# A transformer block with 42 row tiles ahead instead of 38, one catch-up burst instead of two, and three query loads issued by ACT

## The diff under test

There are 42 row tiles ahead of the first column tile instead of 38, and the four extra tiles come behind the first burst alone instead of the first two. The transposes of the first unit's maxima stand behind tile 37 instead of tile 35. Of the six loads of the first queries, SyncE issues the three of the first half of the heads; ACT issues the other three, ahead of its activation of the latents' second half, after it has waited for the queries' low part and for the clearing of the stack.

```diff
--- before.py
+++ after.py
@@ -63,8 +63,8 @@
 BURSTS = TT
 MAX_TILES = (TT // IB) * GH * IB
 
-AHEAD = MAX_TILES + 6
-CATCH_UP = 2
+AHEAD = MAX_TILES + 10
+CATCH_UP = 1
 
 WD_AT = (2, 5) + tuple(BURSTS * e + 4 for e in range(1, EXPERTS - 1))
 
@@ -470,10 +470,10 @@
             return ROW_BANK[n % len(ROW_BANK)]
 
 
-        def load_group(eng, g, which, loaded=None, tokens=slice(0, TOKENS)):
+        def load_group(eng, g, which, loaded=None, tokens=slice(0, TOKENS), halves=range(2)):
             sources = (qT_hi, qT_lo, qT_hi) if which == "q" else (kT_hi, kT_hi, kT_lo)
             stack = (qs if which == "q" else ks)[:, g]
-            for half in range(2):
+            for half in halves:
                 rows = slice(HALF * (g % 2) + BLOCK * half, HALF * (g % 2) + BLOCK * (half + 1))
                 for part in range(3):
                     at = HALF * half + DH * part
@@ -597,7 +597,7 @@
             sp.wait_ge(k1_lo_done, 1)
             load_group(sp, 0, "k", first_k_loaded, first_half)
             sp.wait_ge(q1_lo_done, 1)
-            load_group(sp, 0, "q", first_q_loaded, first_half)
+            load_group(sp, 0, "q", first_q_loaded, first_half, [0])
             sp.wait_ge(k1_lo_done, 3)
             load_group(sp, 0, "k", k_loaded[0], second_half)
             sp.wait_ge(q1_lo_done, 3)
@@ -953,6 +953,9 @@
             latent_hi(0)
             qk_his(0)
             xT_his(T_PROJECT, 1)
+            act.wait_ge(q1_lo_done, 1)
+            act.wait_ge(q_cleared, 1)
+            load_group(act, 0, "q", first_q_loaded, slice(0, NB), [1])
             latent_hi(1)
             values_out(0)
             qk_his(1)
@@ -1322,7 +1325,7 @@
                     pe.wait_ge(v1_done, 4)
                     pe.wait_ge(v_ones_done, 1)
                 row_tile(n)
-                if n == MAX_TILES + 3:
+                if n == MAX_TILES + 5:
                     maxima(0)
             row = AHEAD
             for n in range(UNITS * BURSTS):
```

## The program it belongs to

```python
def _L1_attn_ref(x, Wq, bq, Wl, bl, Wk, bk, Wv, bv, Wo, bo):
    q = (x @ Wq + bq).reshape(B, S, H, Dh)
    latent = x @ Wl + bl
    k = (latent @ Wk + bk).reshape(B, S, H, Dh)
    v = (latent @ Wv + bv).reshape(B, S, H, Dh)
    scores = jnp.einsum('bihd,bjhd->bhij', q, k) * SCALE
    attn = jax.nn.softmax(scores, axis=-1)
    out = jnp.einsum('bhij,bjhd->bihd', attn, v).reshape(B, S, D)
    out = out @ Wo + bo
    return out
...
x = L0_attn_x
x = x + _L0_attn_ref(_layernorm(x, axis=-1), ...)
x = x + _L0_ffn_ref(_layernorm(x, axis=-1), ...)
x = x + _L1_attn_ref(_layernorm(x, axis=-1), ...)
x = x + _L1_ffn_ref(_layernorm(x, axis=-1), ...)
```

## The kernel as it stood

| | |
|---|---|
| Time, median of 3 runs | 500.81 us (500.4 to 505.63) |
| Profiled execution | 500.33 us |
| Span of its slowest core | 498.6 us (all cores 496.3 to 498.6) |
| Busy: PE, DVE, ACT, POOL | 431.7, 346.1, 264.9, 153.3 us |
| Row maxima on DVE (L1649) | 256, busy 154.7 us |
| Exponentials on ACT (L997) | 256, busy 131.4 us |
| Row tiles on PE (L1229) | 256, busy 93.0 us |
| Column tiles on PE (L1291) | 256, busy 77.0 us |
| Granted clock, 152.9 to 155.8 us | 0.87 |
| ACT's activation of the second half of the latents (L933) | starts at 152.92 us |

### Its profile

One profiled execution on the slowest core, in us unless ns is written; L12 is line 12 of the kernel. 1 busy time (PEld: TensorE's weight loads), 2 busy tenths in 40 slices (PEclk: granted clock), 3 DMA queues, 4 the chain that ended last, 5 costly groups with the idle time before them and its releaser, 6 DMA issues.

```text
span 498.6 us, 6924 instructions; the slowest of 8 cores (496.3 to 498.6 us)
## 1 busy us (share of the span) xinstructions
PE 431.7 (87%) x2588; PEld 199.8 (40%) x2588; DVE 346.1 (69%) x678; ACT 264.9 (53%) x470; POOL 153.3 (31%) x153
## 2 busy tenths in 40 slices
PE   1699699786587879988889888899898999999997
PEld 1348548365343211222222222223254655566656
DVE  5743748537885989999999999963474873444435
ACT  2664272744543215888887888897824323222240
POOL 3997538960413000020201102020032233222330
PEclk9989889978567755999999999999998999999999
DMA  7991000001001241000000000000000000000002
GB/s 217 303 244 46 0 2 1 0 1 42 1 7 33 76 103 38 23 2 22 1 24 2 23 22 1 24 2 2 1 0 1 1 0 1 0 3 1 0 1 84
DMA packets 16595, 16.92 MB, mean 34 GB/s; under 512 B 2865, under 2 KB 15026, under 8 KB 16562
## 3 DMA queue, kind: packets, MB, share of 16 engines
q1 hardware_dynamic: 16538, 16.47, 12.0%
q10 hardware_dynamic: 24, 0.02, 0.0%
HBM read 12.16 MB, written 1.05 MB: 26 GB/s over the span
## 4 chain that ended last, share of the span: by engine, by line
PE 45%; DVE 37%; ACT 6%; POOL 6%; issue 3%; DMA 1%; SPq 0%; ACTq 0%; DVEq 0%; POOLq 0%
PE bank L1055 29%; DVE row_max L1649 23%; PE bank L1229 4%; ACT r L997 3%; DVE r L1446 3%; PE bank L1303 2%; PE bank L1069 2%; PE bank L1291 2%; DVE r L1567 2%; POOL rstd L723 1%; PE bank L1313 1%; DVE xT L1466 1%; DVE bn L1427 1%; POOL k_stack L763 1%; POOL x_tok L758 1%
## 5 line engine op out<-in xcount | busy, mean ns | idle before, releaser
L1649 DVE TENSOR_REDUCE row_max<-bank 128x1 f32<-128x512 f32 x256 | 154.7, 678 | 5.3 <-PE bank L1229 5.3
L997 ACT ACTIVATE r<-bank 128x512 f32<-128x512 f32 x256 | 131.4, 607 | 25.3 <-PE bank L1291 25.2
L1229 PE MATMUL bank<-k_stack,q_stack 64*128 64x512 f16 x256 | 93.0, 426 | 7.8 <-DVE row_max L1649 3.8
L1291 PE MATMUL bank<-q_stack,k_stack 64*128 64x512 f16 x256 | 77.0, 393 | 13.5 <-ACT r L997 6.4
L1303 PE MATMUL bank<-r 128*32 128x512 f32 x512 | 69.6, 616 | 2.3 <-ACT r L997 1.3
L819 POOL TENSOR_TENSOR r<-r 128x512 f16<-128x512 f32 x32 | 37.5, 1175 | 78.7 <-ACT r L1017 78.7
L1010 ACT ACTIVATE r<-bank 128x512 f32<-128x512 f32 x32 | 19.0, 597 | 77.1 <-PE bank L1055 77.1
L1721 DVE TENSOR_TENSOR r<-r,bank 128x512 f32<-128x512 f32 x32 | 21.8, 685 | 46.2 <-PE bank L1055 45.0
L1291 PEld LDWEIGHTS bank<-q_stack,k_stack 64*128 64x128 f16 x256 | 18.2, 94 | 86.4 <-ACT r L997 67.6
L1055 PE MATMUL bank<-xT,wg_hi 128*128 128x512 f16 x128 | 44.2, 387 | 1.4 <-DVE xT L1466 1.1
L1055 PE MATMUL bank<-xT,wu_hi 128*128 128x512 f16 x128 | 43.5, 381 | 0.0
(11 more groups left out here) (224 smaller groups left out, 711.8 us busy)
## 6 DMA issues: line engine op xcount, KB each, us to landing
k_stack<-in_L_ffn_Wg_dram SPq DMA_DIRECT2D x1, 2048.0 KB, 10.6
q_stack<-in_L_ffn_Wu_dram SPq DMA_DIRECT2D x1, 2048.0 KB, 18.9
q_stack<-r SPq DMA_DIRECT2D x18, 64.0 KB, 2.3
k_stack<-r SPq DMA_DIRECT2D x18, 64.0 KB, 2.3
x_tok<-in_L_attn_x_dram SPq DMA_DIRECT2D x4, 256.0 KB, 3.9
wd_hi<-in_L_attn_w_dram SPq DMA_DIRECT2D x1, 1024.0 KB, 10.1
wd_lo<-in_L_attn_w_dram SPq DMA_DIRECT2D x1, 1024.0 KB, 13.4
r<-in_L_ffn_Wd_dram SPq DMA_DIRECT2D x4, 256.0 KB, 2.8
```

The source lines that it names most:

```text
L997: act.activation(probs[:, tile % P_SLOTS, :], col_bank((exp_done, tile + 1))[:], ACT.Exp, scale=SCALE).then_inc(exp_done, 1)
L1229: pe.matmul(bank[row_bank_of(n)][:], qs[rows, g, hh % PH, it * P:(it + 1) * P], ks[rows, g, hh % PH, jb * NB:(jb + 1) * NB], start=True, s ...
L1291: pe.matmul(col_bank((exp_done, tile + 1))[:], ks[rows, g, hh % PH, jt * P:(jt + 1) * P], qs[rows, g, hh % PH, ib * NB:(ib + 1) * NB], sta ...
L1649: dve.tensor_reduce(row_max[:, u % 2, it, hh, jb:jb + 1], bank[row_bank_of(n)][:], AX_X, ALU.max)\
```

## Measured

The edit saved 0.73% of the run time.

The kernel after takes 498.56 us in the median; against the kernel before, which took 501.42 us in the same comparison, the ratio is 0.9927 (95% interval 0.9900 to 0.9954), about 3.7 us of 501.4. The ratio leaves out disturbed executions that the medians hold, so it is the better number. In a second comparison the same two kernels gave 0.9936 (0.9919 to 0.9952), about 3.2 us of 503.7.

What follows compares the result with a forecast made beforehand. The prediction took VectorE's row maxima, from 204.5 to 322 us, to set the end. Savings of 1.3 (wait), 1.2 (hole) and 0.7 (clock) summed to 3.2 us, giving 497.6 us, range 494.8 to 500.2.

Steps and rivals of the forecast that it cites:

- VectorE sets the end here, so a microsecond saved ahead of it is saved for good: From 204.5 to 322 us row maxima fill 116.81 of 117.5 us; VectorE idle time removed ahead comes off the whole.
- The wait shrinks by 1.3 us: Before the first row tile TensorE idles 2.95 us for query loads; issuing three from ACT was to save 1.3 us.
- Even odds that the clock holds, 1.5 us if it does: Behind the query wait TensorE runs at 0.50 until 161.8; about even odds of another 1.5 us, counted as 0.7 us.
- Of the hole's 1.83 us some 0.6 stay, and behind it nothing changes: VectorE's idle 1.83 us around the first maxima shrinks to some 0.6, gaining 1.2 us; TensorE stays at 0.50 to 199.
- The rival: TensorE stays at 0.50 four bursts more, 0.7 us VectorE idle in each, ACT's issues delay latents: 502 us; no separate chance.

## Afterwards

### Why the prediction was right, and which of its terms were off

**The outcome and its cause.** The kernel became 3.7 us faster (ratio 0.9927, 0.9900 to 0.9954; 3.2 us in a second comparison), and 497.6 us had been forecast, with a range of 494.8 to 500.2, against a median of 498.56. The cause is time saved in two places ahead of the stretch that VectorE's row maxima fill. Query loads issued by two engines instead of one, and so landing earlier, shorten the way from the end of the latents' matmuls to the first unit's maxima by 4.2 us in the median core (28.05 to 23.84): 2.2 us are wait (3.47 to 1.28), 2.0 are TensorE's clock, which no longer falls over the wait. The longer lead, 42 row tiles ahead of the first column tile instead of 38, shortens the way to the second unit's maxima by 1.4 us (23.39 to 21.99). Each does so alone as well: the loads alone gave 4.2 us in that stretch and a ratio of 0.9981 (0.9950 to 1.0012), the lead alone 1.4 us and 0.9967 (0.9937 to 0.9996). These stretches are the firm part. In the time the two alone add up to 2.6 us, and the interval of the loads alone takes in no change; their effect shows in the median core, 494.5 us against 496.9 on average over ten and 23 executions.

**"VectorE sets the end here, so a microsecond saved ahead of it is saved for good": right up to VectorE's end, not beyond.** From the second unit's maxima to the last row maximum it is 127.3 us on every core of every kernel traced. Behind it, before, 167.2 to 167.5 us followed on all cores; after, 166.0 to 168.8, in the median core 1.0 us more than before. There a dip of TensorE's clock comes out longer on some cores and not at all on one, which takes back up to 1.5 us or adds as much. The lead alone moved it (165.9 to 168.3 us), the loads alone hardly (167.2 to 167.8).

**"The wait shrinks by 1.3 us": mis-sized, it was 2.2.** It was read from the slowest core, which waited 2.95 us, the shortest wait of the eight; that core's wait shrank by 1.8 (to 1.17). The others waited 2.99 to 4.18, longest where the key loads had held SyncE for 4.4 to 4.9 us instead of 3.8. The way it works was as said: ACT's three issues overlap SyncE's three, and the latents' activation was not held up by them: it starts 0.04 us behind the latents' end on all eight cores, before and after.

**"Even odds that the clock holds, 1.5 us if it does": the mechanism held, the size was 2.0.** At even odds the sum carried 0.7 us for it. The clock held on all but one core of the first trace. That it is the clock and not the earlier start was shown by the kernel before with twelve discarded matmuls in the wait: row tiles as late as before, and on six of eight cores 22.5 us instead of 24.7 to the first maxima. On the core that still waited 2.60 us it fell to 0.50, and that core needed 25.06 us; on another that waited 2.46 it did not fall. The Trainium skill tells this in "TensorE: Matmul & The Clock Gate", section "HAM oscillation — how this bites in real kernels": a wait for a DMA between groups of matmuls lets the clock drop, and the next group starts cold. The traces agree for most such waits, with the clock at 0.50 to 0.72 over the first 6 us behind them on all cores of the kernel before; the wait of 2.46 us is the exception.

**"Of the hole's 1.83 us some 0.6 stay, and behind it nothing changes": both halves wrong, the sum nearly right.** The hole is VectorE's idle time behind the first unit's maxima, until row tiles come again beside the first column tiles. 1.32 us stay on the core from which it was read, because the column tiles start 7.22 us behind the maxima instead of 5.59 (medians of eight cores), 1.6 later and not 1.2. But the clock behind the hole did come back sooner (0.71 instead of 0.50 from 186 to 199 us), and one of two later idle gaps of 0.7 us is gone. Together 1.4 us, where 1.2 were forecast; that the two errors nearly cancel is luck. The rival, in which the clock stays low for four bursts more and eats the gain, didn't occur.

**What was left out: the time is that of the slowest of eight cores, and a trace is one execution.** Summed over the core, the terms were too small (3.2 forecast, 4.2 + 1.4 = 5.6 measured in the median core of the traces), and the time moved less, by 3.7. The error in one direction paid for the error in the other, so the closeness of 497.6 us is luck. Part of the difference is known. Behind the last row maximum 1.0 us was lost, which leaves 4.8 us in the median core's span (497.9 to 493.1). And the traced execution of the kernel before was itself slow in its median core: 497.9 us, where 23 others average 496.9. The slowest core need not gain what the median one does: with the loads alone it gained 1.3 us beside 2.4, with the lead alone 2.1 beside 1.0, with both on the second chip 3.2 beside 3.8. That the change spreads the cores further isn't shown: in the traces they lay within 2.3 us before and within 6.0 after, but over 23 executions before within 2.6 to 8.9 (median 6.5), over nine after within 4.6 to 9.2 (median 6.4). What makes a core slow is how late it comes to the latents (149.0 to 154.7 us within one trace, well ahead of anything that was changed), a late load with a fallen clock (3.5 to 3.8 us), and the stretch behind VectorE's end, added up. Curing the clock alone doesn't cure it: with six discarded matmuls in the kernel after, the clock did not fall at the first row tiles on any of eight cores, and the time stayed as it was (0.9942, beside 0.9936 without them on the same chip). Three executions on the first chip had given 0.9884 (0.9835 to 0.9933) with them.

**Open.** Why the loads alone bring 4.2 us to seven cores of one trace, but 2.4 us to the median core over ten executions, was not settled. Part of it is which executions were traced: in the span of the median core, that of the kernel before lay 1.0 us above its average (497.9 against 496.9), that with the loads alone 1.0 below (493.5 against 494.5). What differed inside them can't be told, as one execution per kernel was traced. Why SyncE's six key loads take 3.8 us on one core and 5.2 on another was not tried.

### What to carry to other kernels

Split a burst of small loads over two issuing engines where an engine waits for the last of them, if the second is free at that moment: six loads issued in two threes saved 2.2 us of a 3.5 us wait in the median core, and 2.0 more because TensorE's clock held. Before summing such gains from one core's trace, lay the stretches of all cores side by side, and the spans of the traced execution beside those of the others: the time is the worst sum of eight, and one trace can be a microsecond off its kernel's average. A total that comes out right says little about its terms; here two were too small, and what had been left out made up for it.

### What the runs showed of the hardware

Behind the last row maximum the kernel has one more place where TensorE's clock may fall: a wait of 2.32 us for VectorE ahead of eight transposes in the last layer. Cores that run the same instructions, with the same wait, differ in whether it falls and for how long. Windows of the kernel after, core 0 and then core 5:

```profile
360.00:370.00 10.00, 6.90 (x34) 3.27 (x32) 8.40 (x17) 3.42 (x6) 4.65 (x5) 0.91 0.00 0
370.00:380.00 10.00, 10.00 (x79) 4.67 (x78) 2.34 (x6) 4.29 (x7) 2.31 (x2) 0.75 0.01 2
```

```profile
360.00:370.00 10.00, 8.66 (x56) 5.21 (x54) 7.40 (x16) 2.23 (x4) 4.20 (x5) 1.00 0.00 0
370.00:380.00 10.00, 7.95 (x83) 4.67 (x84) 4.47 (x8) 4.60 (x7) 2.78 (x3) 1.00 0.01 2
```

Core 0 takes 168.8 us from the last row maximum to the end, core 5, whose clock doesn't fall, 166.0: 2.9 us. In the kernel before all eight cores had about the same dip and took 167.2 to 167.5. With the lead alone six cores took 165.9 to 166.4 and two 168.3; with the twelve discarded matmuls and no longer lead three took 166.7 to 167.0, three 167.4 to 167.7 and two 168.5 to 168.7. So a shift of some microseconds far ahead changes how this dip falls out, to either side. How it does was not tried.

A low clock also came without a long wait ahead of the row tiles: on the second chip two cores that had waited only 0.3 us needed 25.2 us to the first maxima. On core 0 the row tiles begin at 156.02 us, and the clock falls 3.8 us later:

```profile
156.00:159.80 3.80, 2.93 (x14) 1.09 (x15) 2.69 (x4) 2.81 (x5) 0.00 (x0) 0.81 0.00 0
159.80:163.20 3.40, 3.40 (x10) 1.20 (x9) 3.38 (x6) 0.69 (x1) 0.00 (x0) 0.50 0.14 39
```

The length of TensorE's idle time just ahead of the row tiles doesn't decide it alone. In the traces the clock fell behind 2.18 us (loads alone) and 2.60 us (both changes), but not behind 2.46 us (both changes); with the twelve discarded matmuls, which leave a shorter idle time, it fell behind 1.38 and 1.40 us on two cores, but not behind 1.52 us on a third.

The first of the two windows above holds the one longer pause of TensorE here, 0.85 us for VectorE. The clock ahead of the fall is 0.81 and not 1.00; on the six cores where it doesn't fall it is 0.81 over the first 6 us too, and with the discarded matmuls all eight cores have 0.81 there and need 22.9 us where the first chip's needed 22.5. The mean granted clock of the cores in that trace of the kernel after is 0.893 to 0.909, where the first trace of the same kernel has 0.921 to 0.941, so a stretch's length is best compared within one chip.
